# An eight-stage MetaFormer block: the order of norm powers, normalising and gate weighing in the expert stages

**Trace summary.** One profiled execution on the slowest core, in us unless ns is written; L12 is line 12 of the kernel. 1 busy time (PEld: TensorE's weight loads), 2 busy tenths in 40 slices (PEclk: granted clock), 3 DMA queues, 4 the chain that ended last, 5 costly groups with the idle time before them and its releaser, 6 DMA issues.

```text
span 1217.3 us, 17389 instructions
## 1 busy us (share of the span) xinstructions
PE 999.3 (82%) x4690; PEld 607.5 (50%) x4690; DVE 706.3 (58%) x2469; ACT 478.3 (39%) x903; POOL 419.7 (34%) x1188
## 2 busy tenths in 40 slices
PE   3666299977989889899888987699898566999998
PEld 2555278754555455555354444455555444444543
DVE  3867677743556545554466656766675445556643
ACT  0322021133455544553245444433333111566664
POOL 4555446630332344325533421125554111111100
PEclk9999985556898889879678777886778766899999
DMA  4400000000000000000000000000000000000000
GB/s 75 80 0 1 1 0 0 1 1 1 1 1 0 0 0 0 0 1 1 0 1 0 0 1 1 1 1 0 0 0 1 0 1 0 5 5 4 9 4 9
DMA packets 26340, 6.27 MB, mean 5 GB/s; under 512 B 24054, under 2 KB 26230, under 8 KB 26294
## 3 DMA queue, kind: packets, MB, share of 16 engines
q1 hardware_dynamic: 26294, 5.73, 2.5%
HBM read 4.68 MB, written 1.05 MB: 5 GB/s over the span
## 4 chain that ended last, share of the span: by engine, by line
PE 46%; issue 13%; DVE 10%; ACT 5%; POOL 2%; DVEq 1%; ACTq 0%; POOLq 0%
PE banks L1363 8%; PE banks L1190 6%; PE banks L1076 4%; PE banks L1077 3%; PE banks L1007 3%; PE banks L1490 3%; PE banks L1380 2%; PE banks L1387 2%; PE banks L1182 2%; DVE V L1641 2%; PE banks L1331 2%; PE banks L1145 2%; DVE weighted L1912 2%; DVE summed L1916 1%; PE banks L1178 1%
## 5 line engine op out<-in xcount | busy, mean ns | idle before, releaser
L888 ACT ACTIVATE scratch<-banks,b 128x512 f32<-128x512 f32 x224 | 144.7, 683 | 57.8 <-PE banks L1077 54.6
L1363 PE MATMUL banks<-scratch,W 128*64 128x512 f32 (+1 forms) x448 | 158.5, 693 | 0.5
L1807 DVE TENSOR_TENSOR scratch<-banks,XR 128x1024 f32<-128x1024 f32 x72 | 87.5, 1224 | 106.1 <-PE banks L1182 78.7
L630 POOL TENSOR_TENSOR rstd<-vareps,neghalf 128x4 f32<-128x4 f32 x64 | 68.1, 1063 | 166.0 <-DVE vareps L1629 161.5
L1076 PE MATMUL banks<-VS,W_hi 128*128 128x512 f32 x240 | 122.3, 510 | 2.2 <-DVE X L1981 1.0
L1077 PE MATMUL banks<-VS,W_lo 128*128 128x512 f32 x240 | 107.6, 449 | 0.0
L686 ACT ACTIVATE VS<-banks 64x256 fp32r<-64x256 f32 x112 | 42.5, 380 | 162.7 <-PE banks L1050 147.5
L1912 DVE SCALAR_TENSOR_TENSOR weighted<-banks,b,cwide 128x512 f32<-128x512 f32 x72 | 53.9, 749 | 88.5 <-PE banks L1363 87.9
L1190 PE MATMUL banks<-scratch,region 128*64 128x256 f32 x576 | 92.7, 450 | 3.6 <-DVE scratch L1807 3.6
L899 ACT ACTIVATE cwide<-banks 128x512 f32<-128x512 f32 x96 | 57.4, 598 | 88.5 <-PE banks L1380 88.2
L1076 PEld LDWEIGHTS banks<-VS,W_hi 128*128 128x128 f32 x240 | 51.8, 216 | 54.3 <-issue 29.0
(11 more groups left out here) (282 smaller groups left out, 2075.4 us busy)
## 6 DMA issues: line engine op xcount, KB each, us to landing
X<-in_x SPq DMA_DIRECT2D x8, 128.0 KB, 2.7
region<-in_L_ffn_W SPq DMA_DIRECT2D x2, 512.0 KB
out<-X SPq DMA_DIRECT2D x8, 128.0 KB, 2.0
W<-in_L_ffn_W SPq DMA_DIRECT2D x1, 512.0 KB
region<-in_L_ffn_W SPq DMA_DIRECT2D x2, 256.0 KB
scratch<-in_L_conv_kernel SPq DMA_DIRECT2D x2, 144.0 KB
W<-in_L_ffn_W SPq DMA_DIRECT2D x1, 256.0 KB
region<-in_L_ffn_w SPq DMA_DIRECT2D x2, 128.0 KB
```

The costliest lines, as they stand in the source:

```text
L630: pool.tensor_tensor(rstd[:], vareps[:], neghalf[:], ALU.pow).then_inc(rstd_ready, 1)
L888: act.activation(hid[:, c % 4, :], bank[c % 2][:, :], ACT.Gelu, bias=b1[s][:, w:w + 1]).then_inc(h_ready, 1)
L1363: ins = pe.matmul(y, W2[s][:, w, :], hid[:, c % 4, :], start=opens, stop=closes, skip_group_check=True)
L1807: vec.tensor_tensor(S[:, k % 3], pair(p), xr, ALU.mult).then_inc(s_ready, 1)
```

**Starting point.**

| what | value |
|---|---|
| time, median of 3 (lowest to highest) | 1216.26 us (1214.29 to 1230.17) |
| the profiled execution's own time | 1219.03 us |
| its span | 1217.3 us |
| TensorE matmul busy | 999.3 us (82%) |
| VectorE busy | 706.3 us (58%) |
| ScalarE busy | 478.3 us (39%) |
| GpSimd busy | 419.7 us (34%) |
| mean granted TensorE clock | 0.827 |

**Task.**

```python
def _ln_t(v, eps=1e-05):
    m = jnp.mean(v, axis=-1, keepdims=True)
    s = jnp.var(v, axis=-1, keepdims=True)
    return (v - m) / jnp.sqrt(s + eps)
...
    logits = xf @ gate_w + gate_b                      # L1_ffn; L2_ffn and L3_ffn alike
    probs = jax.nn.softmax(logits, axis=-1)
    top2_vals, top2_idx = jax.lax.top_k(probs, 2)
    cw = jnp.zeros((N, Ee), dtype=xf.dtype).at[jnp.arange(N)[:, None], top2_idx].add(top2_vals)
    ...
        h = jax.nn.gelu(xf @ w1 + bb1, approximate=False)
        y = h @ w2 + bb2
        return (acc + we[:, None] * y, None)
...
    x = x + _L1_conv_ref(_ln_c(x), ...)
    t = _to_tokens(x)
    t = t + _L1_ffn_ref(_ln_t(t), ...)                 # stage 3
    ...
    t = t + _L2_ffn_ref(_ln_t(t), ...)                 # stage 5
    ...
    t = t + _L3_ffn_ref(_ln_t(t), ...)                 # stage 7, with a second layer norm inside
```

**Change tried.** On GpSimd the norm's power of a later block goes ahead of the gates' power, in all three expert stages; the second power of stage 7's inner norm keeps its place behind the gates' power. On VectorE the normalising (and stage 7's inner statistics) goes behind the first pair of experts, where it stood behind the second. In stages 5 and 7 the gates are weighed right behind that, ahead of the second pair; in stage 3 they stay behind the third. The inner normalising of stage 7 stays behind the second pair. Nothing is added to the work or taken from it.

```diff
@@ GpSimd
                 pool.wait_ge(var_ready, b + (NB * s + 1))
                 pool.tensor_tensor(rstd[:], vareps[:], neghalf[:], ALU.pow).then_inc(rstd_ready, 1)
+
+            def prep_token(b, s):
                 if s == 7:
                     pool.wait_ge(var2_ready, b + 1)
                     pool.tensor_tensor(rstd[:], vareps[:], neghalf[:], ALU.pow).then_inc(rstd2_ready, 1)
...
-                    if s in MOE and (u == 0 or not wrap):
-                        powers(i * 2 + (MOE0[s] + u + 1), s)
                     if u == 0:
                         prep(i * 2 + 2 - wrap, s_next)
                     elif not wrap:
                         prep(i * 2 + 3, s)
+                    if s in MOE and (u == 0 or not wrap):
+                        powers(i * 2 + (MOE0[s] + u + 1), s)
+                    if u == 0:
+                        prep_token(i * 2 + 2 - wrap, s_next)
+                    elif not wrap:
+                        prep_token(i * 2 + 3, s)
...
@@ VectorE
             def prep_norm(b, s, u):
+                prep_values(b, s, u)
+                prep_token(b, s, u)
+
+            def prep_values(b, s, u):
                 vec.wait_ge(rstd_ready, b + (NB * s + 1))
...
+            def prep_token(b, s, u):
+                if s == 7:
                     vec.wait_ge(rstd2_ready, b + 1)
...
                     weight(i, 0, s, u)
                     if s == 5:
                         link(vec.tensor_tensor(xblock(b), xblock(b), V[u][:], ALU.add))
+                    ahead(prep_values, i, u, s, s_next, wrap)
+                    if more and s != 3:
+                        weigh(m + 1, s, 1 - u)
                     weight(i, 1, s, u)
-                    ahead(prep_norm, i, u, s, s_next, wrap)
+                    ahead(prep_token, i, u, s, s_next, wrap)
                     weight(i, 2, s, u)
-                    if more:
+                    if more and s == 3:
                         weigh(m + 1, s, 1 - u)
                     weight(i, 3, s, u)
```

More of the change, by code:

```diff
@@ L672, in _ @@
                 prep(1, s)
+                prep_token(1, s)
                 if s == 0:
```

**Estimate beforehand.** TensorE was taken to set the end, idle at block tails for VectorE's gate weights. About 12, 5 and 2 us from the three expert stages make 19 us, plus 2 us for the clock: 1195 us, between 1176 and 1212.

**After the run.** Faster: a run takes 3.2% less time than it did.

| what | before | after |
|---|---|---|
| time, median of 4 | 1217.28 us | 1180.57 us |
| lowest to highest | 1214.29 to 1230.17 us | 1179.6 to 1183.62 us |
| ratio after to before | | 0.9683, 95% interval 0.9611 to 0.9755 |
| span of the profiled execution | 1217.3 us | 1178.1 us |
| mean granted TensorE clock | 0.827 | 0.856 |

The account below looks back on a forecast made before the run.

Parts of the forecast that it names:

- The chain in the first expert stage: GpSimd's norm power, put first, lets VectorE normalise sooner; gates about 1.8 us earlier in seven blocks, about 12 us.
- the 15.4 us that the prediction put at the block tails: TensorE's idle time for VectorE's gate weights, over the eight blocks of the first expert stage.
- The clock in that stage: Shorter idle gaps could keep TensorE's granted clock up more often; 2 us counted, the rest left to the range.
- The second expert stage: Gates' weights move ahead of the second pair, off the tail, where TensorE idled 5.1 us: about 5 us.
- The third expert stage: Gates' weights move ahead of the second pair; runs almost without such waits, so about 2 us.
- The risk that was named: Last two expert stages: VectorE's second weighting over 2 us later, TensorE waits for a bank, clock falls more often: 1225 us.

**Why the prediction came out right, and which terms were mis-sized.**

The forecast was 1195 us within 1176 to 1212 us; measured were 1180.57 us, a gain of 36.7 us where 21 us were summed up. The path was right, and most of what was missing is one term, the clock, which the forecast had left to the range. By its own chances a time within 2% of before was likelier (0.56) than the gain of over 2% that came (0.41).

**Main cause.** The norm's small power on GpSimd no longer stands behind the 5.43 us of the gates' power, so TensorE's idle time at the tail of each block of the first expert stage became shorter, and TensorE kept its full clock there: that stage went from 125.5 to 96.1 us and its granted clock from 0.78 to 1.00, 29.4 us of the profiled gain of 39.2 us. With GpSimd's part of the change alone the stage took 95.9 us, so nothing else of the change was needed for it.

**The chain in the first expert stage: right.** The prediction had VectorE held up by GpSimd's order, and the gates about 1.8 us earlier for each block, some 12 us in all. With TensorE kept at full speed and the gates left late (constant matmuls in the wait) a block took 15.9 us, and with the change 14.1 us: 1.8 us. Over the stage that is 107.2 less 96.1, or 11.1 us. In one tail of each, the gates are done 13.1 us after the block's residual add with the wait filled and 11.3 us after it with the change. The gates' power indeed starts no later: 0.1 us behind its logits in both kernels. But that seven blocks gave 1.8 us each, as forecast, hung on the clock: in the half-speed blocks before the change the wait for the gates was 1.18 us, no longer than the 1.21 us that is left after it, and VectorE waited there for TensorE (1.81 us at the third pair) and not for GpSimd, so the new order alone had nothing to give to such a block. And 4.4 of the 15.4 us that the prediction put at the block tails lie at the stage's start, where the change does nothing; its sum does not rest on them.

**The clock in that stage: the term that was mis-sized.** The prediction counted 2 us, "it falls in only some of the blocks". Keeping TensorE busy in the wait, with nothing else changed, took the stage from 125.5 to 107.2 us: the clock was worth 18.3 us. The blocks before the change alternated between about 17 us at a granted clock of 0.84 to 0.93 and about 20.8 us at 0.64 to 0.65, and the rows at hand hinted at that: two neighbouring stretches at 0.94 and 0.50, though these were not cut at the blocks' bounds. Half-speed blocks hid their own wait, so the waits that the trace listed (15.4 us for the gates) were less than full speed would have shown.

**The second expert stage: 5 us forecast, 12.6 us measured, and for another reason.** The prediction took the gates' wait off the tail. It did go, but TensorE's idle time there rose from 11.4 to 12.9 us, since it now waits 3.0 us for a bank and 7.1 us for the sum; its busy time fell by 14.1 us at a granted clock of 0.90 instead of 0.77. VectorE's two moves together are worth 13.4 us (1193.97 us with GpSimd's part alone, 1180.57 us with all). With the gates weighed early but the normalising late the kernel took 1191.29 us; with the normalising early but the gates late 1182.63 us, in executions from 1178.89 to 1191.08 us. So the gain needs the earlier normalising, which the prediction gave no time here; that it needs the earlier gates, to which the prediction put its 5 us, is not shown. Why the clock stays up longer is open: with GpSimd's part alone and the wait filled by constant matmuls, the stage still fell to 0.64 in every second block, behind a run of 18 two-column matmuls, and stayed low for about 16 us; with the whole change it falls behind the same run and is back after about 3.5 us.

**The third expert stage: 2 us forecast, none measured.** Its seven steps took 151.4 us before and 151.5 us after. It runs at a granted clock of 1.00 in both kernels, and the wait that was counted does not lie in its steady blocks.

**The risk that was named** (TensorE waiting for a bank because VectorE's second weighting comes later) did appear, with 3.0 us in the second expert stage, and was outweighed. A part was given back elsewhere: the stretch between the first two expert stages grew from 79.0 to 83.2 us, its granted clock going from 0.77 to 0.73. It was 83.2 us too with the old order and the filled wait, so it does not come from the new order; what makes it was not tried.

The clock's behaviour was told here from the rows. On it the Trainium skill, "TensorE: Matmul & The Clock Gate", section "What's actually happening", says that "the default state is throttled, and activity releases the throttle". The first expert stage agrees: with the gates equally late, its granted clock was 0.78 with TensorE idle in the waits and 1.00 with it at work in them.

**What to carry to other kernels.**

Before the sum of the waits is taken for what a change can give, look at the granted clock by block: where blocks of equal work alternate between two lengths, the idle time at their ends can cost more than it lasts. Filling such a wait with matmuls of constants, changing nothing else, can separate the two in one run; read it by stage, as the time of the whole moved by only 6 us here where the stage gained 18.3 us. And on an engine that works in order, a 1 us operation behind a 5.4 us one can set another engine's pace: put first what someone waits for.

**What the runs showed of the hardware that was not expected.**

- TensorE's clock has two levels in these traces, shares of 0.50 and 1.00, that is 1.2 and 2.4 GHz. In the first expert stage of the kernel before it fell about 1 us behind idle times of 0.73 and 2.22 us with 0.44 us of transposes between them, and then stayed low for about 17 us. Behind an idle time of 3.06 us, with the gates made late again in the changed kernel, it stayed low for only about 3 us. A longer wait did not mean a longer slow stretch.
- With idle times of 1.21 us at the tails it did not fall in the whole of the first expert stage of the changed kernel (1.00 over 96.1 us).
- In the second expert stage, with GpSimd's part of the change alone and the wait filled, it fell behind 18 matmuls of two columns (2.32 us in all) with no idle time shown in the 3 us ahead of them, and stayed low for about 16 us; in the changed kernel it was back after about 3.5 us.
- One kernel's time follows where the clock happens to fall: with the gates weighed late, four executions took 1178.89 us at a mean granted clock of 0.866, 1179.78 us at 0.854, 1185.48 us at 0.852 and 1191.08 us at 0.842.
